# One program block instead of four with barriers between them, folded weights moved behind the row transforms, and a quarter of one down projection moved behind the next images' row transforms

## The chip, the cores and the metric

The kernel runs on the eight cores of one Trainium2 chip, four cores on each of two dies. Every core does the same program on four images of its own; nothing passes between cores. A core has five engines that run unsynchronized and wait for each other through semaphores: PE (TensorE, matmuls into PSUM), DVE (VectorE), ACT (ScalarE), POOL (GpSimd) and SP, which here only issues DMAs. The metric is the device time of the slowest core in microseconds.

## The reference, cut to what matters

Two layers act on images of 56 x 56 pixels with 64 channels, 32 images in all, float32:

```python
x = x + depthwise_conv3x3(x, kernel with its centre set to 0)
# AFNO: layer norm, 2-d real FFT, a block-diagonal two-layer MLP on the spectrum, soft shrink, inverse FFT
x = x + afno(ln(x, n1)) ;  x = ln(x, n2)
# Galerkin attention: q, k, v, layer norm of k and v per head, kv = k^T v / N, out = q kv, output projection
x = x + galerkin(x) ;  x = ln(x, n3)
h = gelu(x @ w_up.T + b_up)          # 64 -> 512
x = x + h @ w_down.T + b_down        # 512 -> 64
```

## The kernel before, in words

**Tiling.** A core treats its four images as two pairs. A pair stands with 2 x 64 channels on the 128 partitions, so one chunk of eight image rows is a tile of 128 x 448, and there are seven chunks. The FFT is done as matmuls: a transform along the rows (29 frequencies), a transpose, a transform along the columns; the spectrum is cut into four quarters of 7, 7, 7 and 8 frequencies.

**Stages.** A prologue loads the weights and the first pair, does the convolution (rows 0 to 31 on PE with results moved into place by 16 DMAs of SP at L593, the rest on DVE), the first layer norm, the row transforms (`rows_dft`, L662, seven groups in the order 4, 5, 6, 0, 1, 2, 3) with a copy of each group to SBUF by ACT (`spectrum_copy`, L736), and products of weights that fold norms and biases into later matmuls (`folded_weights`, L683 to L691, eight products on PE into PSUM banks 4 and 7; ACT copies three of the results, DVE one, L874).

Then each pair runs: transposes of the row spectrum ("ZT", L914, eight groups, 29 transposes, into PSUM banks 0 to 7, copied by ACT and DVE in turns at L1182 and L1334), the column transform ("DH", L921), copies to SBUF (L1190, L1344), a move across partitions by four DMAs for each quarter (L902: two images times real and imaginary part), layer one and layer two of the spectral MLP (L938, L953; eight steps, a quarter and an image `b` each), shrink, the inverse transforms, the second norm, attention, the third norm, and up projection, GELU and down projection in seven chunks (L1117, L1317, L1131), with the output sums on DVE (L1521) and four stores by SP (L907).

**The overlap of pair 0 with pair 1.** During pair 0, SP loads the next pair (`xin`, L894); its convolution is done on POOL (L1578, L1580, a multiply and an add for each of eight taps) and DVE; its first norm runs inside the last chunks of the up projection; and its row transforms (`row_transform`, L558, on PE, after the norm on DVE at L546, with copies by ACT at L565) stand at the end of pair 0, behind the last down projection.

**What sets the order.** The order on each engine is written out by hand: an engine's instructions run in program order, and each cross-engine dependency is a semaphore wait. Four program blocks follow one another: the prologue (from L581), pair 0, pair 1 (from L889) and a last one in which SP waits for the stores (L1613). Each block ends with a barrier of all engines. Between blocks stands a second barrier that also clears all semaphores (L876, L1610):

```python
        nc.all_engine_barrier(sems_to_clear=all_sems)          # L876, again L1610 for each pair
```

The first MLP layer waits for all four moves of a quarter before its first step (L930), where the four moves, in the order `b` outside and real/imaginary inside, add to one semaphore (L902):

```python
                        if b == 0 and sub == 0:
                            pe.wait_ge(m_in[n], 64)
```

Of the kernel before, what the change touches and what calls it, by code (L numbers as in the profile page):

```python
# [20 lines left out]
I32 = mybir.dt.int32  # L21
# [21 lines left out]
P = 128  # L43
# [6 lines left out]
QUARTERS = [(0, 7), (7, 7), (14, 7), (21, 8)]  # L50
KW_JOBS = [j for k, n in QUARTERS for j in ((k, 4), (k + 4, n - 4))]
# [193 lines left out]
def build(nc, x, out, groups, places):  # L245

    ctx = ExitStack()
    with ctx:
# [6 lines left out]
        def sem(name):  # L255
# [74 lines left out]
        first_in, mid_in, top_in, low_in, prep_in, kept_in, x1_in = (  # L330
            sem(n) for n in ("first_in", "mid_in", "top_in", "low_in", "prep_in", "kept_in", "x1_in"))
        diag_out, conv_mm, conv_act, tap_out, conv_pool = (
            sem(n) for n in ("diag_out", "conv_mm", "conv_act", "tap_out", "conv_pool"))
        eps_set, w_mm, w_act, w_sel, w_sign, w_fold_mm = (
            sem(n) for n in ("eps_set", "w_mm", "w_act", "w_sel", "w_sign", "w_fold_mm"))

        ones_out = sem("ones_out")
        x_in, conv_done = sem("x_in"), sem("conv_done")
        ln1_mm, ln1_out, ln1_sq, ln1_sum, ln1_std, ln1_rstd, x_norm = (
            sem(n) for n in ("ln1_mm", "ln1_out", "ln1_sq", "ln1_sum", "ln1_std", "ln1_rstd", "x_norm"))  # L340

        dw_mm, dw_out, dc_in, zw_ready, zt_mm, zt_act, zt_dve, dh_mm, f_act, f_dve = (
            sem(n) for n in ("dw_mm", "dw_out", "dc_in", "zw_ready", "zt_mm", "zt_act", "zt_dve", "dh_mm", "f_act", "f_dve"))
        v_dve, v_pool = sem("v_dve"), sem("v_pool")
        m_in = [sem(f"m_in{n}") for n in range(len(QUARTERS))]

        l1_mm, relu_act, relu_dve, l2_mm, over_out, spec_out = (
            sem(n) for n in ("l1_mm", "relu_act", "relu_dve", "l2_mm", "over_out", "spec_out"))
        st_mm, st_act, st_dve, ih_mm, v_out, vt_mm, vt_act, vt_dve, iw_mm, x2_out = (
            sem(n) for n in ("st_mm", "st_act", "st_dve", "ih_mm", "v_out", "vt_mm", "vt_act", "vt_dve", "iw_mm", "x2_out"))  # L350

        ln2_mm, ln2_sq, ln2_sum, ln2_std, ln2_rstd, ln2_out, x3_mm, x3_out = (
            sem(n) for n in ("ln2_mm", "ln2_sq", "ln2_sum", "ln2_std", "ln2_rstd", "ln2_out", "x3_mm", "x3_out"))
        kv_mm, kc_out, kv_sqd, kv_summed, kv_stdd, kv_rstdd, k_hat, kv_acc = (
            sem(n) for n in ("kv_mm", "kc_out", "kv_sqd", "kv_summed", "kv_stdd", "kv_rstdd", "k_hat", "kv_acc"))
        kvt_ready, kv_chain, t1_mm, t1_out, mix_mm, mix_ready = (
            sem(n) for n in ("kvt_ready", "kv_chain", "t1_mm", "t1_out", "mix_mm", "mix_ready"))

        x4_mm, x4_kept, ln3_sq, ln3_sum, ln3_guess, ln3_rstd, ln3_out = (
            sem(n) for n in ("x4_mm", "x4_kept", "ln3_sq", "ln3_sum", "ln3_guess", "ln3_rstd", "ln3_out"))  # L360
        ut_mm, u_act, u_dve, up_mm, gelu_out, down_mm, res_out, o_out = (
            sem(n) for n in ("ut_mm", "u_act", "u_dve", "up_mm", "gelu_out", "down_mm", "res_out", "o_out"))
        all_sems = range(sems[0].num, sems[-1].num + 1)
        assert len(all_sems) == len(sems)
# [1272 lines left out]
```

## Time and profile before

| | |
|---|---|
| three runs | 372.41, 375.4 and 376.88 us, median 375.4 us |
| the profiled execution | 376.26 us, span of its slowest core (core 1) 374.5 us |
| spans of cores 0 to 7 | 370.0, 374.5, 370.5, 369.2, 369.7, 368.0, 367.8, 370.4 us |
| mean granted clock of cores 0 to 7 | 0.991, 0.986, 1.000, 0.995, 1.000, 0.995, 1.000, 0.995 |
| core 1, busy share of the span | PE 92%, DVE 64%, ACT 59%, POOL 23% |

The span runs from the first to the last instruction of a core. The profiled execution took 1.8 us more than the longest span. The granted clock is the share of TensorE's full clock that the chip granted; 1.00 is 2.4 GHz and 0.50 is 1.2 GHz. Between brackets at the end of a row stands how long the engine had been idle before it and what released it. A PE row counts two instructions for each float32 matmul. PEq and SPq are the instruction queues of PE and SP: barriers, waits and DMA issues stand there.

### The profile page before, as it was taken

How to read it: one execution, taken by the hardware profiler on the slowest of the kernel's cores; microseconds unless marked ns; L12 is line 12 of the kernel's file. 1: busy time of each engine (PE TensorE's matmuls, PEld its weight loads, DVE VectorE, ACT ScalarE, POOL GpSimd, SP SyncE). 2: the span in 40 equal slices, each digit the busy share in tenths (PEclk: the TensorE clock that was granted, in tenths of full speed). 3: DMA queues.
4: the chain of work that ended last, by engine and by line, in shares of the span. 5: the costliest groups of instructions: out<-in, count | busy, mean ns of one | idle time of the engine just before them, and what ended most of it. 6: DMA issues, size and time to landing. Idle time of an engine off the chain costs nothing. (4 is left out here: it accounts for less than half of the span.)

```text
span 374.5 us, 7295 instructions; the slowest of 8 cores (367.8 to 374.5 us)
## 1 busy us (share of the span) xinstructions
PE 344.3 (92%) x2842; PEld 222.7 (59%) x2842; DVE 239.4 (64%) x436; ACT 219.2 (59%) x456; POOL 87.6 (23%) x103
## 2 busy tenths in 40 slices
PE   0899799999998998999989798999999899899996
PEld 0589762248996885434545792324999688444342
DVE  3967348875687958998366344787568795842211
ACT  1177548761369949656455533786136994876462
POOL 2100079992003821334200000000000481101000
PEclk9999999999999999999999996999999999999999
DMA  7612362000000000001010025000000000000111
GB/s 187 231 28 76 136 164 55 0 2 2 2 0 1 4 2 0 0 2 74 2 50 25 26 54 126 0 2 2 2 2 1 1 2 2 0 0 0 76 49 51
DMA packets 5522, 13.43 MB, mean 36 GB/s; under 512 B 1008, under 2 KB 4336, under 8 KB 5232
## 3 DMA queue, kind: packets, MB, share of 16 engines
q1 hardware_dynamic: 5488, 12.96, 11.9%
q8 instruction: 23, 0.38, 0.4%
q14 instruction: 11, 0.09, 0.1%
HBM read 5.50 MB, written 3.21 MB: 23 GB/s over the span
## 5 line engine op out<-in xcount | busy, mean ns | idle before, releaser
L1317 ACT ACTIVATE big<-ps,up_b 128x448 f32<-128x448 f32 x112 | 61.3, 650 | 36.7 <-PE ps L1117 36.6
L1117 PE MATMUL ps<-u_sb,up_w 64*128 64x448 f32 x224 | 50.2, 559 | 2.6 <-ACT u_sb L1297 2.1
L1359 DVE TENSOR_SCALAR big<-ps,kept_w 128x392 f32<-128x392 f32 (+1 forms) x64 | 38.0, 636 | 15.9 <-PE ps L938 15.3
L1201 ACT ACTIVATE big<-ps,kept_w 128x392 f32<-128x392 f32 (+1 forms) x64 | 35.0, 598 | 19.9 <-PE ps L938 18.5
L1131 PE MATMUL ps<-big,kept_w 128*64 128x448 f32 x224 | 45.6, 546 | 0.0
L1117 PEld LDWEIGHTS ps<-u_sb,up_w 64*128 64x128 f32 x224 | 21.1, 186 | 29.4 <-issue 18.6
L1604 POOL TENSOR_SCALAR ostage<-u_sb,first_w,y_b 128x448 f32<-128x448 f32 x14 | 18.8, 1340 | 81.1 <-DVE u_sb L1514 57.3
L938 PE MATMUL ps<-parts,l_w 32*128 32x392 f32 (+1 forms) x256 | 34.8, 571 | 2.4 <-DMA parts<-parts 2.4
L494 DVE SCALAR_TENSOR_TENSOR x<-xin,first_w,x 128x880 f32<-128x880 f32 (+7 forms) x21 | 30.4, 1447 | 0.5
L1021 PE MATMUL ps<-kv_w,flat 128*112 128x256 f32 x112 | 29.3, 383 | 1.1 <-ACT flat L1269 1.1
L953 PE MATMUL ps<-big,kept_w 128*32 128x392 f32 (+1 forms) x256 | 29.8, 539 | 0.0
L1584 POOL MEMSET tk<- 112x8 f32 x14 | 1.6, 112 | 118.5 <-PE ps L1044 118.5
L1131 PEld LDWEIGHTS ps<-big,kept_w 128*64 128x64 f32 x224 | 14.6, 136 | 22.4 <-issue 16.5
L1578 POOL TENSOR_SCALAR tap_p<-xin,first_w 128x880 f32<-128x880 f32 (+3 forms) x8 | 19.6, 2450 | 30.4 <-DMA xin<-in_x_dram 29.7
L938 PEld LDWEIGHTS ps<-parts,l_w 32*128 32x128 f32 x256 | 12.3, 191 | 24.0 <-ACT big L1201 17.0
L1594 POOL TENSOR_TENSOR khat<-big,kv_rstd 112x256 f32<-112x256 f32 x28 | 18.0, 646 | 27.7 <-DVE kv_rstd L1419 26.8
L498 DVE TENSOR_REDUCE ln_sum<-sq 112x8 f32<-112x512 f32 x28 | 18.9, 680 | 6.7 <-ACT sq L1262 4.9
L1521 DVE TENSOR_TENSOR ostage<-ps,ostage 128x448 f32<-128x448 f32 x14 | 8.7, 622 | 19.7 <-PE ps L1131 19.4
L630 PE MATMUL ps<-xin,ostage 32*32 32x440 f32 (+3 forms) x288 | 11.2, 670 | 10.6 <-DMA xin<-in_x_dram 10.6
L1246 ACT ACTIVATE big<-ps 112x512 f32<-112x512 f32 x28 | 20.7, 738 | 0.0
L1021 PEld LDWEIGHTS ps<-kv_w,flat 128*112 128x112 f32 x112 | 17.7, 176 | 4.9 <-ACT flat L1269 2.4
L1238 ACT ACTIVATE big<-ps 112x512 f32<-112x512 f32 x28 | 20.5, 731 | 0.0
(156 smaller groups left out, 635.4 us busy)
## 6 DMA issues: line engine op xcount, KB each, us to landing
parts<-parts SPq DMA_DIRECT2D x24, 98.0 KB, 2.2
xin<-in_x_dram SPq DMA_DIRECT2D x1, 1568.0 KB, 7.9
big<-in_prep_dram SPq DMA_DIRECT2D x1, 1345.0 KB, 12.9
out_dram<-ostage SPq DMA_DIRECT2D x2, 672.0 KB, 3.2
x<-parts SPq DMA_DIRECT2D x16, 56.0 KB, 2.0
parts<-parts SPq DMA_DIRECT2D x8, 112.0 KB, 2.3
out_dram<-ostage SPq DMA_DIRECT2D x2, 448.0 KB, 2.6
out_dram<-ostage SPq DMA_DIRECT2D x4, 224.0 KB, 2.0
```

Of the source, the lines that this page charges most:

```text
L494: dve.scalar_tensor_tensor(to, src, tap_weight(i, row), before, ALU.mult, ALU.add).then_inc(conv_done, 1)
L938: pe.matmul(bank(job % 6, cols), l1_w[rows, sub * P:(sub + 1) * P], f_mov[rows, b, quarter(n)], start=True, stop=True).then_inc(l1_mm, 1)
L953: mm = pe.matmul(ps[32 * q:32 * q + 32, 6 + step % 2, 0:cols], wt["w_l2"][:, c * 32:(c + 1) * 32], f_hid[:, step % 2, j, 0:cols], start=(h ...
L1021: mm = pe.matmul(ps[0:T2, t % 6, s * 2 * P:(s + 1) * 2 * P], x3[:, at:at + T2], kv_w[:, :], start=True, stop=True)
L1117: pe.matmul(bank(banks[job], CH), up_w[rows, u * P:(u + 1) * P], u_sb[rows, c % U_SLOTS, :], start=True, stop=True).then_inc(up_mm, 1)
L1131: mm = pe.matmul(ps[b * C:(b + 1) * C, down_banks[c], 0:CH], wt["w_down"][:, u * C:(u + 1) * C], m_hid[:, c % 2, 2 * u + b, :], start=(u = ...
L1201: act.activation(f_hid[:, step % 2, c, 0:cols], bank(job % 6, cols), ACT.Relu, bias=wt["b_l1"][:, CHUNK_OF[c]:CHUNK_OF[c] + 1]).then_inc(r ...
L1238: act.activation(kv_sq[0:T2, t % 4, :], bank(t % 6, BANK, T2), ACT.Square, scale=DH ** -0.5)\
L1246: act.activation(kc[0:T2, t % 6, :], bank(t % 6, BANK, T2), ACT.Copy).then_inc(kc_out, 1)
L1317: act.activation(m_hid[:, c % 2, j, :], bank(banks[job], CH), ACT.Gelu, bias=up_b[:, j // 2:j // 2 + 1]).then_inc(gelu_out, 1)
L1359: dve.tensor_scalar(f_hid[:, step % 2, c, 0:cols], bank(job % 6, cols), wt["b_l1"][:, CHUNK_OF[c]:CHUNK_OF[c] + 1], 0.0, ALU.add, ALU.max)\
L1578: pool.tensor_scalar(product, src, tap_weight(t, rows[0]), None, ALU.mult).then_inc(tap_out, 1)
```

## The change

All four blocks become one. The prologue's code is cut into functions of one engine each (`first_tensor` and so on), each pair's likewise (`pair_tensor` and so on), and each engine runs the three pieces one after the other. Waits that counted from zero in each pair now count on (`groups_done`, `jobs_done`, `steps_done`), or use a semaphore for each pair. What the barriers ordered is now waited for at the place that needs it:

- ZT waits for all seven spectrum copies; for pair 1, ZT group 1 waits for the last output of pair 0 (its PSUM bank is the one of that down projection); for pair 0, group 4 waits for the copies of the folded weights. ZT's groups go in the order 0, 2, 1, 3, ...
- the column transform of pair 0 waits for the 16 moves of the prologue (`x1_in`) and the last group of weights.
- The load of the next pair waits for the convolution that reads the same tile, where it stood behind the barrier.
- The clearing barrier stands once, at the very end, behind SP's wait for the last store.

Three steps are moved besides. The folded weights' products stand behind all seven row transforms of the prologue, and DVE, not ACT, copies their four results. The last of the four pieces of pair 0's last down projection stands behind the seven row transforms of pair 1. And each quarter's moves have one semaphore for each image `b`, so that a step of layer one waits for its own image's two moves. ACT's sign change of the second layer's weights stands earlier in the prologue.

```diff
+ZT_ORDER = (0, 2, 1, 3, 4, 5, 6, 7)
...
-                for i in range(3):
-                    rows_dft(i)
-                folded_weights()
-                for i in range(3, 7):
-                    rows_dft(i)
+            for i in range(7):
+                rows_dft(i)
+            folded_weights()
...
-        nc.all_engine_barrier(sems_to_clear=all_sems)
...
+            dve.wait_ge(w_fold_mm, 1)
+            dve.tensor_copy(kv_w[:, :], ps[:, FOLD_BANK, 0:2 * P])
+            dve.tensor_copy(gc[:, :], ps[:, FOLD_BANK, 2 * P:3 * P])
+            dve.tensor_copy(wo_v[:, :], ps[:, FOLD_BANK, 3 * P:4 * P])
+            dve.scalar_tensor_tensor(wq_g[:, :], wt["k_image_first"][:, :], qb[:, :], ps[:, PREP_BANK, 0:P], ALU.mult, ALU.add)\
+               .then_inc(fold_out, 1)
...
+                if not final:
+                    sp.wait_ge(conv_mm, 1)
+                    sp.wait_ge(conv_done, len(DVE_ROWS) * len(TAPS))
+                    sp.dma_start(xin[:, :], x[pair + 1, :, :]).then_inc(x_in, 16)
...
+                            sp.dma_start(*moved(b, ri, quarter(n))).then_inc(m_in[n][b], 16)
...
+                pe.wait_ge(spectrum_copied, NT // 4)
+                for g in ZT_ORDER:
+                    first, n = KW_JOBS[g]
+                    if pair > 0 and g == DOWN_BANKS[False][NCH - 1]:
+                        pe.wait_ge(o_out, groups_done)
+                    if pair == 0 and g == FOLD_BANK:
+                        pe.wait_ge(fold_out, 1)
...
+                if pair == 0:
+                    pe.wait_ge(kept_in, 16)
+                    pe.wait_ge(x1_in, 256)
...
+                    if sub == 0:
+                        pe.wait_ge(m_in[n][b], 32 * (pair + 1))
...
+                for u in range(UC if final else UC - 1):
+                    down(NCH - 1, u)
+                if not final:
+                    pe.wait_ge(gelu_out, NCH * 2 * UC)
+                    pe.wait_ge(o_out, groups_done + LN1_FROM)
+                    for g in range(NT // 4):
+                        row_transform(pe, g)
+                    down(NCH - 1, UC - 1)
```

**PE at the end of the prologue.** Before (L662 row transforms, L683 to L691 folded weights, L914 ZT):

```order
L687 MATMUL ps<-first_w,big 128x128
L688 MATMUL ps<-big 128x128
L689 MATMUL ps<-big 128x128
L691 MATMUL ps<-big 128x128
L662 MATMUL ps<-first_w,tk 128x116 x16
L581 UNCONDITIONAL_BRANCH
L909 UNCONDITIONAL_BRANCH
L914 MATMUL ps<-first_w,flat 112x128 x29
```

Now (L556 row transforms, L577 to L585 folded weights, L908 ZT):

```order
L538 MATMUL ps<-big,parts 112x128 x64
L556 MATMUL ps<-first_w,tk 128x116 x28
L577 MATMUL ps<-big 128x256
L578 MATMUL ps<-big 128x128
L579 MATMUL ps<-big 128x128
L580 MATMUL ps<-first_w,big 128x128
L581 MATMUL ps<-first_w,big 128x128
L582 MATMUL ps<-big 128x128
L583 MATMUL ps<-big 128x128
L585 MATMUL ps<-big 128x128
L908 MATMUL ps<-first_w,flat 112x128 x29
```

The eight products stand between the last row transform and the first transpose, where the two branches of the block ends stood.

**PE between the pairs, with the semaphores it waits for.** Before (L558 row transforms of pair 1, L914 ZT, L921 DH):

```order
L558 MATMUL ps<-first_w,tk 128x116 [waits dw_out,x_norm]
L558 MATMUL ps<-first_w,tk 128x116 x3
L889 UNCONDITIONAL_BRANCH
L909 UNCONDITIONAL_BRANCH [waits barrier_Pool_Activation_PE_DVE_SP_release]
L914 MATMUL ps<-first_w,flat 112x128 x29
L921 MATMUL ps<-kept_w,tk 128x112 [waits zt_act]
```

Now (L865 row transforms, L1128 down projection, L908 ZT, L918 DH):

```order
L865 MATMUL ps<-first_w,tk 128x116 [waits next_dw_out,next_norm]
L865 MATMUL ps<-first_w,tk 128x116 x3
L1128 MATMUL ps<-big,kept_w 64x448 [waits gelu_out_0]
L1128 MATMUL ps<-big,kept_w 64x448
L908 MATMUL ps<-first_w,flat 112x128 [waits next_dw_out]
L908 MATMUL ps<-first_w,flat 112x128 x7
L908 MATMUL ps<-first_w,flat 112x128 [waits o_out]
L908 MATMUL ps<-first_w,flat 112x128 x20
L918 MATMUL ps<-kept_w,tk 128x112 [waits zt_act_1]
```

Two matmuls of the down projection stand behind the row transforms; the barrier's wait became one for the copies and, eight transposes later, one for the output sum.

**SP at the end of the prologue.** Before (L593 the 16 moves into place, L894 the next pair's load, L902 the first quarter's moves):

```order
L593 DMA x_0<-parts 32x448 [waits conv_act]
L593 DMA x_0<-parts 32x448 x3
L581 UNCONDITIONAL_BRANCH [waits x1_in]
L890 UNCONDITIONAL_BRANCH [waits barrier_Pool_Activation_PE_DVE_SP_release]
L894 DMA xin<-in_x_dram 128x3136
L902 DMA parts<-parts 64x392 [waits f_dve,f_act]
```

Now (L489, L883 and L891 in the same places):

```order
L489 DMA x_0<-parts 32x448 [waits conv_act]
L489 DMA x_0<-parts 32x448 x3
L883 DMA xin<-in_x_dram 128x3136 [waits conv_done,conv_mm]
L891 DMA parts<-parts 64x392 [waits f_dve_0,f_act_0]
L891 DMA parts<-parts 64x392 x3
```

The next pair's load follows the last of the 16 moves at once, without the wait for their landing and the barrier.

## Rows read from the trace of the kernel before

**Rows 1.** The cores: span and mean granted clock.

```profile
core 1: 374.5 us, clock 0.986
core 2: 370.5 us, clock 1.000
```

**Rows 2.** Timeline of core 1 (start, us busy, engine, line), end of the prologue.

```profile
33.37 0.61 PE L683 MATMUL ps<-big 128*128 128x256 f32 x2
...
35.38 3.73 PE L662 MATMUL ps<-first_w,tk 112*128 112x116 f32 x32
...
36.49 0.69 DVE L841 TENSOR_TENSOR tk<-ps,ln_rstd 112x512 f32<-112x512 f32 x1
...
37.10 0.34 DVE L874 SCALAR_TENSOR_TENSOR wq_g<-big,qb,ps 128x128 f32<-128x128 f32 x1
...
41.29 3.35 PE L914 MATMUL ps<-first_w,flat 128*112 128x128 f32 x29 [2.19 <-PEq L876]
```

**Rows 3.** Timeline of core 1, from pair 0 to pair 1.

```profile
199.80 4.73 PE L1131 MATMUL ps<-big,kept_w 128*64 128x448 f32 x24
...
203.58 4.30 DVE L546 TENSOR_TENSOR tk<-tk,ln_rstd 112x512 f32<-112x512 f32 x7
...
204.47 6.51 PE L558 MATMUL ps<-first_w,tk 112*128 112x116 f32 x56
...
211.01 0.65 ACT L565 ACTIVATE flat<-ps,first_w 128x464 f32<-128x464 f32 x1 [0.23 <-PE ps L558]
212.90 5.02 PE L914 MATMUL ps<-first_w,flat 128*112 128x128 f32 x29 [1.93 <-PEq L1610]
```

**Rows 4.** Stretch of core 1: length, busy time of each engine, granted clock, DMA.

```profile
215.00:217.00 2.00, 2.00 (x12) 1.99 (x11) 0.59 (x2) 1.03 (x2) 0.00 (x0) 0.50 0.00 0
```

**Rows 5.** Timeline of core 1: layer one's start in pair 0 and pair 1.

```profile
51.91 2.60 PE L938 MATMUL ps<-parts,l_w 32*128 32x392 f32 x16 [0.80 <-DMA parts<-parts]
...
57.77 0.86 PE L953 MATMUL ps<-big,kept_w 128*32 128x392 f32 x8
...
225.94 3.35 PE L938 MATMUL ps<-parts,l_w 32*128 32x392 f32 x16 [1.56 <-DMA parts<-parts]
...
234.78 0.87 PE L953 MATMUL ps<-big,kept_w 128*32 128x392 f32 x8
```

**Rows 6.** The chain that ended last, core 1: start, us, what.

```profile
221.86 4.04 DMA parts<-parts
```

**Rows 7.** Timeline of core 2, PE: layer one's start in both pairs.

```profile
52.22 1.26 PE L938 MATMUL ps<-parts,l_w 32*128 32x392 f32 x10 [0.69 <-DMA parts<-parts]
...
224.37 2.19 PE L938 MATMUL ps<-parts,l_w 32*128 32x392 f32 x13 [1.43 <-DMA parts<-parts]
```

**Rows 8.** DMA issues, core 1: KB each, median us from issue to landing.

```profile
parts<-parts SPq DMA_DIRECT2D x24, 98.0 KB, 2.2
xin<-in_x_dram SPq DMA_DIRECT2D x1, 1568.0 KB, 7.9
big<-in_prep_dram SPq DMA_DIRECT2D x1, 1345.0 KB, 12.9
```

**Rows 9.** Source line L1610, core 1: ns min/median/max, first and last start.

```profile
L1610 SPq DRAIN  x2: 7/7/7, 211.9 to 372.8; - x2
...
L1610 SPq EVENT_SEMAPHORE  x2: 17/17/17, 212.8 to 373.7; - x2
```

**Rows 10.** Timeline of core 1, SP: the 16 moves of the prologue.

```profile
24.30 11.02 SPq L593 DMA_DIRECT2D x<-parts  x16
```

**Rows 11.** Timeline of core 1, POOL: the first tap, pair 0.

```profile
49.23 2.54 POOL L1578 TENSOR_SCALAR tap_p<-xin,first_w 128x896 f32<-128x896 f32 x1 [29.66 <-DMA xin<-in_x_dram]
```

**Rows 12.** Timeline of core 7: a tap of POOL and layer one's start, pair 0.

```profile
50.31 2.07 POOL L1580 TENSOR_TENSOR x<-xin,tap_p 128x896 f32<-128x896 f32 x1
...
50.69 3.25 PE L938 MATMUL ps<-parts,l_w 32*128 32x392 f32 x16 [0.44 <-DMA parts<-parts]
```

**Rows 13.** Source line L1348, core 7: ns min/median/max, first and last start.

```profile
L1348 DVE TENSOR_SCALAR flat<-flat,dc_b x2: 241/922/1603, 50.8 to 224.3; 128x56 f32<-128x56 f32 x2
```

More of the change, by code:

```diff
@@ L345, in build @@
[L345 to L353, printed above, removed]
@@ L361, in build @@
[L361 to L364, printed above, removed]
+        first_in, mid_in, top_in, low_in, prep_in, kept_in, x1_in = (sem(n) for n in (
+            "first_in", "mid_in", "top_in", "low_in", "prep_in", "kept_in", "x1_in"))
+        diag_out, conv_mm, conv_act, conv_done, eps_set, cols_out = (sem(n) for n in (
+            "diag_out", "conv_mm", "conv_act", "conv_done", "eps_set", "cols_out"))
@@ L579, in conv_place, with first_sync @@
             return parts[:, r * CH:(r + 1) * CH]
+        def first_sync(sp):
+            sp.dma_start(group_sb["first"][:, :], groups["first"]).then_inc(first_in, 16)
+            for row, n, arrived in X_PARTS:
+                at = slice(row * W, (row + n) * W)
+                sp.dma_start(xin[:, at], x[0, :, at]).then_inc(arrived, 16)
+            sp.dma_start(group_sb["prep"][:, :], groups["prep"]).then_inc(prep_in, 16)
+            sp.dma_start(group_sb["kept"][:, :], groups["kept"]).then_inc(kept_in, 16)
+            for r in range(4):
+                sp.wait_ge(conv_act, r + 1)
+                for c in range(4):
+                    sp.dma_start(x1_of[0][32 * r:32 * r + 32, c * CH:(c + 1) * CH], conv_place(r)[32 * c:32 * c + 32, :])\
+                      .then_inc(x1_in, 16)
@@ L581, in build @@
+        programs = [pair_programs(pair) for pair in range(PAIRS)]
+        all_sems = range(sems[0].num, sems[-1].num + 1)
+        assert len(all_sems) == len(sems)
         with nc.Block() as block:
@@ L595, in _ @@
-                sp.wait_ge(x1_in, 256)
+                first_sync(sp)
+                for pair_sync, _, _, _, _ in programs:
+                    pair_sync(sp)
+                sp.wait_ge(stored, 16 * PAIRS * len(STORES))
+            @block.tensor
+            def _(pe):
+                first_tensor(pe)
+                for _, pair_tensor, _, _, _ in programs:
+                    pair_tensor(pe)
+            @block.scalar
+            def _(act):
+                first_scalar(act)
+                for _, _, pair_scalar, _, _ in programs:
+                    pair_scalar(act)
@@ L597, in _ @@
+            @block.vector
+            def _(dve):
+                first_vector(dve)
+                for _, _, _, pair_vector, _ in programs:
+                    pair_vector(dve)
             @block.gpsimd
             def _(pool):
[L599 to L603 removed]
@@ L1613, in build @@
-        with nc.Block() as block:
-            @block.sync
-            def _(sp):
-                sp.wait_ge(stored, 16 * PAIRS * len(STORES))
+                first_gpsimd(pool)
+                for _, _, _, _, pair_gpsimd in programs:
+                    pair_gpsimd(pool)
+        nc.all_engine_barrier(sems_to_clear=all_sems)
 def kernel(**inputs):
```

1826 lines of the change are left out of this document (899 added, 927 removed).

## The prediction

> **What bounds the kernel now.** I read the cores first: core 1 sets the time, and beside it only core 2 matters, the slowest of those whose granted clock never fell [rows 1]. The profiled execution took 376.26 us, 1.8 more than core 1's span of 374.5; the median of the three runs, 375.4, is 0.9 lower. I make the sum against the profiled execution and compare with the median at the end.
>
> PE is busy 92% of core 1's span, so a gain must come out of PE's idle time, or out of time in which PE is busy at half clock. I therefore went to the timeline where the change works and looked in PE's rows for idle times and for rows longer than their like.
>
> - *End of the prologue* [rows 2]. The row transforms end at 35.38 + 3.73 = 39.11; the transposes ZT start at 41.29, 2.19 idle, released by the barrier.
> - *Between the pairs* [rows 3]. The row transforms end at 204.47 + 6.51 = 210.98, the last copy at 211.66, ZT starts at 212.90, 1.93 idle before it, again the barrier. These 29 transposes then take 5.02 us; the same 29 took 3.35 in the prologue's row [rows 2]. A stretch inside them has PE busy throughout and a granted clock of 0.50, that is 1.2 GHz [rows 4]. So this idle time costs core 1 a second time, 5.02 - 3.35 = 1.7 us.
> - *Layer one's start* [rows 5]. In pair 0 PE stands 0.80 for the moves, in pair 1 1.56. From start to layer two it is 57.77 - 51.91 = 5.86 in pair 0, but 234.78 - 225.94 = 8.84 in pair 1: another 3.0 us at half clock. The chain has the late move, 4.04 us [rows 6], where the median move lands in 2.2 [rows 8]. Core 2 has the same gaps, 0.69 and 1.43, with no fall of the clock [rows 7].
>
> **The change part by part**, for core 1.
>
> *Prologue, barrier gone and folded weights moved.* The eight products take 35.38 - 33.37 = 2.01 us [rows 2]. Without them in their midst the row transforms follow the norm on DVE, whose last group ends at 36.49 + 0.69 = 37.18; one group of PE is 3.73/4 = 0.93, so they end at about 38.3 with 0.2 for the handover (estimate). The products fill PE to 40.3, and cover the last spectrum copy (0.65, [rows 3]). ZT starts at 40.3, where it was 41.29: -0.9, rounded down. At best the whole 2.19 goes; at worst nothing. DVE's four copies of the products start only at 40.3, and are now queued ahead of its own ZT copies: 0.34 each [rows 2], the widest twice that, 1.7 in all, to 42.0. ZT's group 4 waits for them; 14 transposes stand ahead of it, 14 x 3.35/29 = 1.6 us, to 41.9. So I take 0; between 0 and 1.2 if the copies have to wait for a slot on DVE.
>
> *The waits for the 16 moves and the kept weights* stand before the column transform, at 40.3 + 3.35 = 43.7. SP issues its last move at 24.30 + 11.02 = 35.3 [rows 10], and with 2.2 of landing it is there at 37.5. Price 0; rival three says when not. ACT's sign change and its lost copies lie in ACT's idle time: 0.
>
> *Moves waited for by image, pair 0.* The first image's two moves are issued two issues before the last two, so they are there when the column transform ends: -0.8. Bounds: 0 and 0.8.
>
> *Pair boundary.* The last quarter of the down projection's last chunk is 4.73/6 = 0.79 [rows 3]: PE has finished the rest 0.79 earlier, at 203.74. The first norm ends at 203.58 + 4.30/7 = 204.2 [rows 3], 0.45 of PE idle and new. The row transforms then end at 204.2 + 6.51 = 210.7, the down piece covers the copy (0.65) to 211.5, and ZT starts there, not at 212.90: -1.3 with 0.1 for the handover. ZT's second wait, for the output sum, has the first eight transposes as cover. Bounds: 0, and the 1.93 in full.
>
> *Clock at the boundary.* No fall without the long idle time before ZT: -1.7.
>
> *Moves by image, pair 1:* -1.6 of idle and -3.0 of half clock behind it; bounds 0 and those.
>
> *End.* The clearing barrier stands now behind the wait for the last store, where it ran beside it. From drain to release it took 373.7 - 372.8 = 0.9 [rows 9]: +0.9, bounds 0 and 0.9.
>
> *POOL's earlier taps.* SP loads the next pair right after the 16 moves, at 35.3, without the wait for their landing and the barrier; with 7.9 us from issue to landing [rows 8] the taps start at 43.2, where they started at 49.23 [rows 11]. They run beside DVE from the column transform on. One DVE instruction suffers from that: core 7 shows L1348 begin inside a tap and end with it, 50.83 + 1.60 = 52.43 against 50.31 + 2.07 = 52.38 [rows 12, 13]; undisturbed it takes 0.24. The first step's relus are queued behind it on DVE, and layer one's sixth product waits for their banks. On core 1 it escaped by luck, starting where one tap ended and the next hadn't begun; now a tap is always under way. Of a tap of 2.07 to 2.54 it meets half on average: 1.2, less the 0.2 it takes anyway: +1.0, bounds 0 and 2.2.
>
> In the Trainium skill, "SBUF — State Buffer", section "Who interferes with whom", DVE and GpSimd share one pair of ports, held exclusively for the whole instruction, and whoever comes second blocks fully; core 7's row agrees, with 1.60 for 0.24. By that rule the hold could be a whole tap, which is rival two's end and not the sum's.
>
> Sum for core 1: 374.5 - 0.9 - 0.8 - 1.3 - 1.7 - 1.6 - 3.0 + 0.9 + 1.0 = 367.1. For core 2, which had no clock to win back: 370.5 - 0.9 - 0.7 - 1.3 - 1.4 + 0.9 + 1.0 = 368.1. Core 2 then sets the time: 368.1 + 1.8 = **369.9 us**, 1.5% under the median. Most of what core 1 gains is lost behind core 2.
>
> **The rivals.**
>
> *One: the clock still falls somewhere on the slowest core.* For it: 0.45 of new idle before the first row transform, and any hold on DVE makes PE idle later. Against: no idle time of PE shorter than core 1's 1.56 is followed by a fall in these rows; 1.43 on core 2 is not [rows 7]. Price: one fall at 1.7 [rows 3] gives 371.6, at 3.0 [rows 5] 372.9.
>
> *Two: POOL holds DVE for a whole tap.* The hold is 2.5 less 0.3, not 1.0: +1.2; PE then idles long enough for a fall of 3.0 behind it: 369.9 + 1.2 + 3.0 = 374.1. Against: it takes a worst phase on the slowest core.
>
> *Three: the early load delays the last of the 16 moves* (slower). All 128 x 3136 of it are now under way together with the last moves. The row for it is `big`'s load, of like size, 12.9 us to landing [rows 8]: if the last move lands only then, it is there at 35.3 + 12.9 = 48.2, the column transform stands 48.2 - 43.7 = 4.5 us, and the clock falls behind it, 3.0: 377.4, slower than before. It decides from the point at which the last move lands after 43.7. Against: 8.4 us of slack, and the moves are issued first. Should a fall follow in more places than one, it would pass the 1% bound.
>
> *Four: the barriers go and nothing comes of it*, as the change puts other waits in their place (the folded products stand in front of ZT; the row transforms wait for the norm): core 2 370.5 - 0.7 - 1.4 + 0.9 + 1.0 = 369.4, and with 0.9 for the wait for the folded copies, inside its bounds of 0 to 1.2, 370.3: 372.1.
>
> **How the numbers follow.** The forecast has 0.64; its own range is 367.5 to 371.2: down if the hold is 0 (-1.0) and the prologue's 2.19 goes in full (-1.3), 367.6; up if the hold is 2.2 (+1.2), 371.1. Rival one has 0.14, rival four 0.10, two and three 0.06 each. The range is 367.5 to 372.3: it takes in the forecast, rival four and rival one's lower price, and leaves out 0.06 + 0.06 + 0.02 for the rest of rival one, and some 0.05 for the ends. What a measurement can tell from no change is about 1% of 375.4, 3.8 us: faster means under 371.6. The whole of the forecast and 0.06 of rival one lie under it: 0.70. Same: 0.08 of rival one, 0.10 of four, 0.06 of two, 0.02 of three: 0.26. Slower by over 1%, above 379.2: 0.04 of rival three.
>
> **What would show it.** *Barriers:* PE's idle before ZT under 0.3 in both places, ZT at about 40.3, and 3.35 us long in pair 1. *Images:* layer one follows the column transform within 0.3 in both pairs, no row of 5.86's like grows to 8.84. *Load:* first tap at about 43. *Hold:* L1348 between 0.24 and 2.5 on DVE in pair 0, and PE's idle time among the first products of layer one grown by as much. *End:* the drain behind the last store's wait, 0.9 longer. *Spans:* all eight within about 2 us and clocks at 1.000. The prediction is wrong if a granted clock under 0.99 stays on the slowest core, if PE stands at the column transform for the 16 moves, or if ZT stands for the folded copies over 1 us.

## The result, and the profile after

Over 21 executions each the change took 369.66 us in the median, the kernel before 375.4; the ratio is 0.9898, with a 95% interval of 0.9867 to 0.9928. The prediction was 369.9. Executions in which a whole die ran at a lower clock (three of the change's 21) are left out of what follows, and on the chip of three later runs, where cores 4 to 7 had a lower clock in the kernel before too, only cores 0 to 3 are read. Of the change's other 18 executions 13 took 368.37 to 369.97 us and five 372.47 to 373.70. In each of these five one core has a granted clock of 0.990 and stands 2 to 5 us behind the next. The profiled one is of the five: 373.12 us.

The cores of that execution (the rows that answer to [rows 1]):

```profile
core 1: 366.0 us, clock 0.999
core 2: 365.4 us, clock 0.999
...
core 6: 371.0 us, clock 0.990
```

Core 6 sets the time; the other seven take 365.4 to 366.8 us. Between the longest span and the time lie 2.1 us, where it was 1.8.

**End of the prologue**, timeline of core 1 (start, us busy, engine, line), answering to [rows 2]:

```profile
34.87 2.04 PE L556 MATMUL ps<-first_w,tk 112*128 112x116 f32 x16 [0.28 <-DVE tk L723]
...
36.75 0.61 PE L577 MATMUL ps<-big 128*128 128x256 f32 x2
...
38.75 3.33 PE L908 MATMUL ps<-first_w,flat 128*112 128x128 f32 x29
38.95 0.42 DVE L756 COPY kv_w<-ps 128x256 f32<-128x256 f32 x1 [3.30 <-PE ps L585]
...
41.92 1.27 PE L918 MATMUL ps<-kept_w,tk 112*128 112x112 f32 x10
```

The 2.19 us before ZT are gone. The row transforms do wait for DVE's norm (0.28); the eight products follow at once and ZT follows them. DVE copies the products from 38.95 on, and ZT does not stand for them; nor does the column transform stand for the 16 moves.

**Between the pairs**, same view, answering to [rows 3]:

```profile
202.24 6.48 PE L865 MATMUL ps<-first_w,tk 112*128 112x116 f32 x56 [0.62 <-DVE tk L853]
...
208.65 0.97 PE L1128 MATMUL ps<-big,kept_w 128*64 128x448 f32 x4
208.75 0.65 ACT L872 ACTIVATE flat<-ps,first_w 128x464 f32<-128x464 f32 x1 [0.24 <-PE ps L865]
...
209.55 3.38 PE L908 MATMUL ps<-first_w,flat 128*112 128x128 f32 x29
```

The down projection's last piece runs beside the last copy, and ZT, 3.38 us long here and on all eight cores, is at full clock.

**Layer one of pair 0, core 6**, with POOL and DVE:

```profile
49.40 2.52 PE L935 MATMUL ps<-parts,l_w 32*128 32x392 f32 x14
...
49.73 2.06 POOL L1577 TENSOR_TENSOR x<-x,tap_p 128x880 f32<-128x880 f32 x1
50.04 1.78 DVE L1346 TENSOR_SCALAR flat<-flat,dc_b 128x56 f32<-128x56 f32 x1
...
52.41 0.29 PEld L935 LDWEIGHTS ps<-parts,l_w 32*128 32x128 f32 x2 [1.13 <-DVE big L1357]
52.41 1.39 PE L935 MATMUL ps<-parts,l_w 32*128 32x392 f32 x2 [0.50 <-DVE big L1357]
53.73 1.53 PE L950 MATMUL ps<-big,kept_w 128*32 128x392 f32 x8
```

L1346 (L1348 before) starts inside a tap and ends with it. The relus stand behind it on DVE, and PE stands 0.50 us for them. That 0.50 runs from a modelled end of the matmul before; the weight load of the same matmuls (PEld) stands 1.13, and the loss is larger still: from layer one's first product to layer two's it is 53.73 - 49.40 = 4.33 us, where a core without a hold takes 2.53. From then on PE's rows have nearly twice their length: L950 takes 1.53 where core 1 has 0.86. The stretch behind it (columns: length; busy us and instructions of PE, PEld, DVE, ACT, POOL; granted clock; DMA share; GB/s):

```profile
53.00:55.00 2.00, 2.00 (x10) 0.20 (x8) 1.05 (x2) 0.00 (x0) 1.92 (x2) 0.50 0.70 161
```

PE is busy throughout at 1.2 GHz. Core 1 has almost the same hold, by source line (ns min/median/max), and almost the same wait, in the timeline, and no fall:

```profile
L1346 DVE TENSOR_SCALAR flat<-flat,dc_b x2: 241/1000/1760, 49.1 to 220.0; 128x56 f32<-128x56 f32 x2
```

```profile
51.46 0.92 PE L935 MATMUL ps<-parts,l_w 32*128 32x392 f32 x2 [0.47 <-DVE big L1357]
```

**The end, core 1**, by source line, answering to [rows 9]:

```profile
L1613 SPq COMPARE_BRANCH  x1: 33/33/33, 364.3 to 364.3; - x1
...
L1645 POOLq DRAIN  x1: 41/41/41, 364.6 to 364.6; - x1
...
L1645 POOLq EVENT_SEMAPHORE_RANGE_CLEAR  x1: 744/744/744, 365.1 to 365.1; - x1
L1645 SPq EVENT_SEMAPHORE  x1: 17/17/17, 365.9 to 365.9; - x1
```

At 364.3 SP has waited out the last store; the block's end and the clearing barrier, of which the clearing alone is 0.744 us, follow it one after the other.

The eight cores of both profiled executions by stage, in us. "First row transform" is L662 before and L556 in the change, "second" L558 and L865. Each number is worked out from the start or end of PE's rows on each core; a single one is the mean of the eight.

| stage on PE | before | change | predicted step | measured step |
|---|---|---|---|---|
| first row transform to ZT, pair 0 | 10.70 | 9.68 | -0.9 | -1.02 |
| ZT, pair 0 | 5.0 on cores 0 and 5, 3.35 on six | 3.33 | none | -1.7 on two cores |
| idle between column transform and layer one, pair 0 | 0.13 to 0.86, mean 0.6 | none | -0.7, -0.8 | -0.6 |
| layer one, pair 0, to second row transform | 152.5, core 7 153.1 | 152.4 on four cores, 153.4 to 153.8 on three, 156.9 on core 6 | +1.0 | 0; +0.9 to +1.3; +4.4 |
| second row transform to ZT | 8.43 | 7.31 | -1.3 | -1.12 |
| ZT, pair 1 | 5.02 on four cores, 3.35 on four | 3.38 | -1.7 on core 1 | -1.6 on four cores |
| idle before layer one, pair 1 | 1.43 to 1.56 on cores 1, 2, 4 | none | -1.4, -1.6 | -1.5 on three cores |
| layer one, pair 1, to last down product | 142.4 to 142.5, core 1 145.5 | 142.2 | -3.0 on core 1 | -3.3 on core 1, -0.3 elsewhere |
| last down product to the span's end | 3.58 | 5.04 (4.48 to 5.38) | +0.9 | +1.46 |
| time less longest span | 1.8 | 2.1 | none | +0.3 to +0.4 |

The first row transform starts between 28.4 and 31.0 us in both kernels, a different core late in each execution. From there to the last down product every core that meets no hold and no fall takes the same time, so that this start, and the tail, which differs by 0.9 us between cores, pick the slowest core of an undisturbed execution.

### The profile page after: what moved, and what is told of

It reads as the page before. It is cut to its first block, busy times and chain, and to the rows that moved or that the text cites. A ratio compares the mean times of both kernels' runs of the same rounds, so it can differ in the third digit from the quotient of the medians.

```text
span 371.0 us, 7248 instructions; the slowest of 8 cores (365.4 to 371.0 us)
## 1 busy us (share of the span) xinstructions
PE 343.9 (93%) x2842; PEld 221.4 (60%) x2842; DVE 241.6 (65%) x439; ACT 217.9 (59%) x453; POOL 87.5 (24%) x103
## 4 chain that ended last, share of the span: by engine, by line
PE 71%; ACT 12%; DVE 8%; issue 4%; DMA 2%; POOL 2%; SPq 0%; ACTq 0%; POOLq 0%; DVEq 0%
PE ps L1114 10%; PE ps L1128 10%; PE ps L935 8%; PE ps L950 7%; PE ps L918 3%; PE ps L1041 3%; PE ps L1049 3%; PE ps L997 3%; PE ps L524 3%; DMA xin<-in_x_dram 2%; ACT big L1235 2%; PE ps L1008 2%; ACT big L1243 2%; PE ps L865 2%; PE ps L908 2%
## 5 line engine op out<-in xcount | busy, mean ns | idle before, releaser
L1128 PE MATMUL ps<-big,kept_w 128*64 128x448 f32 x224 | 45.9, 547 | 0.0
L935 PE MATMUL ps<-parts,l_w 32*128 32x392 f32 (+1 forms) x256 | 35.8, 574 | 0.5 <-DVE big L1357 0.5
L950 PE MATMUL ps<-big,kept_w 128*32 128x392 f32 (+1 forms) x256 | 29.8, 538 | 0.0
L1128 PEld LDWEIGHTS ps<-big,kept_w 128*64 128x64 f32 x224 | 14.6, 136 | 22.0 <-issue 16.0
```

The lines of the kernel that those rows point to most:

```text
L935: pe.matmul(bank(job % 6, cols), l1_w[rows, sub * P:(sub + 1) * P], f_mov[rows, b, quarter(n)], start=True, stop=True).then_inc(l1_mm, 1)
L950: mm = pe.matmul(ps[32 * q:32 * q + 32, 6 + step % 2, 0:cols], wt["w_l2"][:, c * 32:(c + 1) * 32], f_hid[:, step % 2, j, 0:cols], start=(h ...
L1128: mm = pe.matmul(ps[b * C:(b + 1) * C, down_banks[c], 0:CH], wt["w_down"][:, u * C:(u + 1) * C], m_hid[:, c % 2, 2 * u + b, :], start=(u = ...
```

## The experiments

My theory: the gain is the moves by image, then the barriers' idle time; the loss is the serial tail, and the hold of one DVE instruction by POOL's taps, behind which the clock falls on some core in one execution out of four. The rivals are in the expectations.

**Take the hold away.** L1346 is needed only by DVE itself, far later, so it can stand anywhere in between.

```diff
-                dve.wait_ge(zt_mm, steps_done + 1)
-                dve.tensor_scalar(zw[:, 0, :, 0], zw[:, 0, :, 0], dc_b[:, :], None, ALU.add).then_inc(zw_ready, 1)
...
                 for g in range(3, 8, 2):
                     spectrum_copies(g)
+                dve.wait_ge(zt_mm, steps_done + 1)
+                dve.tensor_scalar(zw[:, 0, :, 0], zw[:, 0, :, 0], dc_b[:, :], None, ALU.add).then_inc(zw_ready, 1)
                 dve.wait_ge(zw_ready, pair + 1)
```

> The change, with the one DVE instruction that POOL's taps hold (L1346) moved on DVE behind the spectrum copies; nothing else differs. Theory 'hold': the hold on this instruction is what makes PE wait in layer one of pair 0, and what the clock falls behind on one core of some executions. Then from layer one's start to the row transforms of pair 1 every core takes 152.4 to 152.5 us (in the changed kernel's profile 152.4 to 153.8, on core 6 156.9), no core has a clock of 0.990, the times of 372 to 374 us that 5 of 18 executions of the change show are gone, and the median is 368.6 us. Rival 'the clock falls by itself': the stage gets 0 to 1.3 us shorter, but executions with one core at 0.990 and 372 to 374 us stay, about one in four, and the median is 369.3.

Timeline of core 6, PE:

```profile
48.78 2.60 PE L935 MATMUL ps<-parts,l_w 32*128 32x392 f32 x16
51.31 0.87 PE L950 MATMUL ps<-big,kept_w 128*32 128x392 f32 x8
```

Layer one runs through. The stage takes 152.40 to 152.46 on all eight cores: the hold is what cost the 1 us. The five comparable executions took 368.98 to 369.56 with no core under 0.995. Five executions are few where five of 18 had a fall, but with the four runs below that move L1346 too (products put back, quarter in front, barrier alone, best together) there are 35, and none took over 371.25. The two large falls that a trace shows, on core 6 above and on core 4 of the run with the tail opened below (hold 1.63, PE's wait 0.35), stand right behind the hold. So the large falls stood behind it; a smaller one, in the best run below, came without. The median, 369.47, is 0.9 over the expected 368.6: the late starts (up to 30.9 us) still pick the slowest core.

**Another way round: load the next pair later**, so that no tap runs yet when L1346 comes.

```diff
                     sp.wait_ge(conv_done, len(DVE_ROWS) * len(TAPS))
+                    sp.wait_ge(zt_mm, 8)
                     sp.dma_start(xin[:, :], x[pair + 1, :, :]).then_inc(x_in, 16)
```

> The change, but SP issues the next pair's load only when the last transposes ZT of pair 0 are done (at about 43 us instead of 35); L1346 stays where the change has it. Theory 'hold by earlier taps': the load lands at about 50.5, behind L1346, which then takes 0.24 us on all cores; from layer one to pair 1's row transforms every core takes 152.4, and executions of 372 to 374 us are gone: median about 369.3. Rival 'the load is what must be early': its packets now run beside the first quarters' moves, PE stands for them 0.1 to 0.8 us at the first steps of layer one, and the median is 369.7 to 370.5.

This run and two below are read from cores 0 to 3. Core 1 (L1347 is L1346 here, L936 layer one): by source line, PE in the timeline, and a stretch; between them the load among the DMA issues (KB, us to landing) on the page, which is core 5's (core 1 has 10.6):

```profile
L1347 DVE TENSOR_SCALAR flat<-flat,dc_b x2: 243/244/244, 49.7 to 227.4; 128x56 f32<-128x56 f32 x2
```

```profile
53.96 4.10 PE L936 MATMUL ps<-parts,l_w 32*128 32x392 f32 x16 [4.79 <-DMA parts<-parts]
```

```profile
xin<-in_x_dram SPq DMA_DIRECT2D x1, 1568.0 KB, 10.4
```

```profile
54.00:56.00 2.00, 2.00 (x10) 1.15 (x12) 0.29 (x1) 0.33 (x1) 2.00 (x1) 0.50 0.98 269
```

L1346 is free, as the theory said (0.24 on cores 0 to 3). But the time is 378.68, slower than before (ratio 1.0098, 1.0065 to 1.0130). Neither expectation had the size: with the load issued just ahead of the first quarter's moves, PE stands 2.3 to 4.8 us for them, and its clock is at 0.50 for 7 to 10 us. On core 1 the load is issued at 42.81 and lands at 53.4; PE starts layer one at 53.96. The early load is thus worth more than the hold it causes, against a load at this place; no place in between was tried. This is the mechanism of the prediction's rival three at another place: a large load ahead of small moves that PE waits for.

**The moves by image, taken back and done alone.** Taken back in the change:

```diff
-                    if sub == 0:
-                        pe.wait_ge(m_in[n][b], 32 * (pair + 1))
+                    if b == 0 and sub == 0:
+                        pe.wait_ge(m_in[n][0], 32 * (pair + 1))
+                        pe.wait_ge(m_in[n][1], 32 * (pair + 1))
```

> The change, but the first step of a quarter waits for all four moves again, as in the kernel before. Theory 'images': PE stands 0.1 to 0.9 us before layer one in pair 0 on every core, and about 1.5 us in pair 1 on two or three of the eight; the median rises by 1 to 2 us to 370.5 to 371.5, more where the clock falls behind the 1.5 us. Rival 'moves hidden': in the one block the moves start earlier against the column transform, PE stands under 0.1 us in both places, and the median stays within 0.5 of 369.5.

Core 0, timeline, pair 0 and pair 1 (L936 is layer one):

```profile
51.10 2.57 PE L936 MATMUL ps<-parts,l_w 32*128 32x392 f32 x16 [0.96 <-issue]
...
220.55 2.60 PE L936 MATMUL ps<-parts,l_w 32*128 32x392 f32 x16
```

In pair 0 all cores stand 0.1 to 1.0 us again (mean 0.57), as the theory had it. In pair 1 of this one traced execution none does: there the theory missed. The median of four executions is 370.57, 0.9 over the change (the kernel before took 375.35 beside this run and 375.4 beside the change).

Done alone in the kernel before:

```diff
-                        if b == 0 and sub == 0:
-                            pe.wait_ge(m_in[n], 64)
+                        if sub == 0:
+                            pe.wait_ge(m_in[n][b], 32)
```

> The kernel before, with one semaphore for each image's moves and nothing else of the change. Theory 'images': layer one follows the column transform within 0.1 us in both pairs on all cores; of the before's gaps 0.1 to 0.9 us go in pair 0, 1.5 in pair 1 on the cores that have them, and with the latter the 3.0 us of half clock behind; the barriers' idle times and the 5.0 us of transposes at half clock stay. The median is 372.5 to 373.5 against 375.4. Rival 'the straggler only moves on': PE stands at the second image's step instead, by the same sum, and the median is within 0.7 us of 375.4.

The median is 371.72, ratio 0.9920 (0.9886 to 0.9955), better than expected. Layer one stands in neither pair; the barriers' idle times stay, and a ZT at half clock on seven of the eight cores, here mostly in pair 0 (core 0):

```profile
40.45 5.02 PE L914 MATMUL ps<-first_w,flat 128*112 128x128 f32 x29 [2.23 <-PEq L876]
...
51.86 2.92 PE L938 MATMUL ps<-parts,l_w 32*128 32x392 f32 x16
```

Of the kernel before's 16 comparable executions beside it 11 took 374.7 us or more; of these ten none took over 372.02. Done alone, the small edit to the waits thus takes 3.6 us off the 375.35 of this chip; taken back in the change, it costs 0.9. What it saves in pair 1 depends on a move that comes late on some cores only, as the next paragraph shows, so no fixed share of the whole gain can be put down to it; that this explains all of the difference is not shown.

**Why pair 1 stands only sometimes.** On cores 1, 2 and 4 of the kernel before the fourth move lands 1.4 to 1.5 us behind the column transform's end, on the other five just ahead of it. The late move goes with a packet on the instruction queue; core 2, just before its column transform ends at 222.94 (queue: packets, MB, share):

```profile
q8 instruction: 1, 0.02, 8.0%
```

> As the run named e7_pair_barrier, but the first step of a quarter waits for all four moves, as in the kernel before: a look at what makes the fourth move late in pair 1. In the kernel before, the three cores that stand about 1.5 us there (1, 2 and 4) are the three on which a packet of 16 KB on the instruction queue starts 0.85 to 1.2 us before the column transform ends; on the other five it starts 0.4 to 0.6 us before its end, and they don't stand. In the run named e2_moves_joint no such packet lies there, and no core stands. In e7_pair_barrier the packet starts 0.8 to 1.2 us before the end on all eight cores. Theory 'fetch': the packet holds up the fourth move, so here most cores stand 1.3 to 1.6 us before layer one of pair 1, and exactly those whose packet starts over 0.8 us ahead of the column transform's end. Rival 'chance of the move itself': none or one to three cores stand, whatever the packet does. In pair 0 all stand 0.1 to 1.0 us under either.

No such packet lay there in this run (one execution, 373.75), on any core, and no core stood in pair 1: it fits the theory without testing it. The landing of the move says more, as it can be read whether or not PE waits for it. In all 13 traces, of 104 cores, the fourth move of pair 1 lands 1.1 to 1.7 us behind the column transform's end on 13, and on these 13 alone the packet starts 0.85 to 1.22 us ahead of that end; elsewhere it starts at most 0.84 ahead, or behind it. Ten of the 13 are in runs that wait by image (six in the barrier run below), and PE stands on none of these: that is what the waits by image save. Packet and late move go together without exception; that the one causes the other is likely and not shown, as no run moves the packet alone. In the Trainium skill, "Runtime: NRT & Kernel Launch", section "Instruction fetch mechanics", an engine's instructions are refilled in blocks of 16 KiB by a DMA queue of its own, mostly hidden; the packets here have that size (16384 bytes), and on the three cores that stood, if they are the cause, they were not hidden.

**The end.** The clearing barrier ahead of the wait for the last store:

```diff
-                sp.wait_ge(stored, 16 * PAIRS * len(STORES))
...
         nc.all_engine_barrier(sems_to_clear=all_sems)
+        with nc.Block() as block:
+            @block.sync
+            def _(sp):
+                sp.wait_ge(stored, 16 * PAIRS * len(STORES))
```

> The change, with the clearing barrier ahead of the wait for the last store, and that wait in a last block of its own, as in the kernel before. Theory 'serial tail': from the last down product to the span's end takes 3.0 to 4.3 us, mean 3.6, as before, where the change has 4.5 to 5.4, mean 5.05; the time falls by 1.4 us, to a median of 368.0. Rival 'the last block costs what the barrier costs': its own end adds a barrier, the tail stays over 4.6, and the median within 0.5 us of 369.5.

Core 1 by source line:

```profile
L1644 POOLq EVENT_SEMAPHORE_RANGE_CLEAR  x1: 748/748/748, 362.4 to 362.4; - x1
...
L1646 SPq COMPARE_BRANCH  x1: 33/33/33, 364.2 to 364.2; - x1
```

The clearing runs while the store is under way. The tail is 3.3 to 4.3 us, mean 3.88, 1.16 less than the change, and between span and time lie 1.86 instead of 2.15. Two executions took 367.26 and 367.89, two 371.24 and 371.46: the hold is still in this kernel, and each of the latter has one core at 0.991. The median of four, 369.57, is the middle of two kinds and says little; the stage says it.

**The folded products put back** (with L1346 moved, as in all that follow):

```diff
-            for i in range(7):
-                rows_dft(i)
-            folded_weights()
+            for i in range(3):
+                rows_dft(i)
+            folded_weights()
+            for i in range(3, 7):
+                rows_dft(i)
```

> The change with L1346 moved as in the run named e1_dc_later, and the folded products put back behind the third row transform, where the kernel before had them; DVE still copies all four results. Theory 'cover': the products behind the row transforms are what covers the norm's end and the last spectrum copy; put back, row transforms and products take 8.5 us in a row and the last copy and its handover 0.9 lie open: from the first row transform to ZT 9.4 us, 0.3 less than the change's 9.68, with 0.9 of idle time before ZT. Rival, as the prediction's step had it (the move is worth the 0.9 it was priced at): 10.3 or more. Time within 0.5 us of e1_dc_later.

Timeline of core 1 (L910 is ZT):

```profile
33.82 3.73 PE L556 MATMUL ps<-first_w,tk 112*128 112x116 f32 x32
38.28 3.38 PE L910 MATMUL ps<-first_w,flat 128*112 128x128 f32 x29 [0.74 <-ACT flat L629]
```

9.24 us on all cores, 0.44 less than with the products behind: the theory, and a little more. Put back, they no longer cover the copy, 0.74 lies open, but the row transforms no longer wait for DVE's norm. So the barrier's going, with all four copies on DVE, is worth 1.46 here (10.70 to 9.24), and moving the products gives 0.44 of it away. The median of ten executions is 369.62, as expected within 0.5 us; three of the ten took 370.74 to 371.25, each with a core at 0.995 that takes 368.6 to 369.1 us; what held these cores is open.

**The down projection's last quarter put back in front:**

```diff
-                for u in range(UC if final else UC - 1):
+                for u in range(UC):
                     down(NCH - 1, u)
...
                         row_transform(pe, g)
-                    down(NCH - 1, UC - 1)
```

> The change with L1346 moved as in the run named e1_dc_later, and the last quarter of pair 0's last down projection put back in front of the row transforms of pair 1. Theory 'cover': the quarter (0.79 us) no longer covers the last copy; from layer one of pair 0 to the row transforms 152.4 + 0.4 = 152.8, from these to ZT 7.31 or 7.4, with about 0.9 of idle time before ZT: sum 0.4 to 0.6 more than 152.4 + 7.3. Rival 'it fills the wait for the norm as well there': the sum within 0.1 of the change's. A fall of the clock in ZT would show as 4 to 5 us for it instead of 3.38. Time +0.5 against e1_dc_later, +2 where the clock falls on the slowest core.

Timeline of core 1:

```profile
202.02 6.51 PE L865 MATMUL ps<-first_w,tk 112*128 112x116 f32 x56
209.27 3.38 PE L908 MATMUL ps<-first_w,flat 128*112 128x128 f32 x29 [0.74 <-ACT flat L872]
```

The rival holds: 152.50 + 7.25 = 159.75 against 152.42 + 7.31 = 159.73. In front, the quarter fills the 0.62 that PE else waits for the norm; behind, the 0.74 that it else waits for the last copy. The median of four executions is 368.79. That is 0.8 under the run above on the same chip, though its stages add to 0.44 more: the 0.44 is read from the stages and not seen in the time.

**A barrier alone between the pairs**, nothing cleared: the one block becomes two, prologue and pair 0, then pair 1.

```diff
+        for at in range(PAIRS):
+            if at:
+                nc.all_engine_barrier()
+            with nc.Block() as block:
...
```

> The change with L1346 moved as in the run named e1_dc_later, in two blocks with the end of the first and a barrier of all engines between the pairs; nothing is cleared there. Theory 'barrier': PE stands 1.4 to 1.9 us before ZT of pair 1 (every engine's drain, the last output sum and the store's issue, two barriers), so row transforms to ZT take 8.7 to 9.2 instead of 7.31, and on one to five of the eight cores ZT then takes 4 to 5 us instead of 3.38, as the clock falls: the time rises by 1.5 to 3.5 us over e1_dc_later. Rival 'only the clearing cost': PE's idle under 0.8, ZT 3.38 on all cores, time +0.6 at most.

Timeline of core 1, and of core 2 of the run above that has joint waits besides:

```profile
210.81 3.35 PE L908 MATMUL ps<-first_w,flat 128*112 128x128 f32 x29 [1.78 <-PEq L1613]
```

```profile
211.36 5.02 PE L908 MATMUL ps<-first_w,flat 128*112 128x128 f32 x29 [1.81 <-PEq L1614]
```

The idle time is there without the clearing, 1.8 us, and the stage takes 9.18 instead of 7.31. Against the run with the down quarter in front, on the same chip, the median rises by 370.54 - 368.79 = 1.75. The clock fell behind it on none of the eight cores here, on core 2 of the four readable ones of the other run, and on four of eight before (core 1 in [rows 3]): it can follow such an idle time and need not.

**What is best together.** L1346 moved, the tail opened, the products put back:

> The change with three edits: L1346 behind the spectrum copies, the clearing barrier ahead of the wait for the last store, and the folded products back behind the third of the seven row transforms. If the three are independent, the stages add: layer one to the row transforms of pair 1 152.4 us on every core, the tail 3.9 instead of 5.2 with another 0.3 gone outside the span, and row transforms to ZT 9.4 instead of 9.7: 369.5 - 1.3 - 0.3 - 0.3 = 367.6, with no execution above 369.5 from a clock at 0.99. If the slowest core's start (its row transforms begin at 28.4 to 30.9) sets the time, whatever is saved behind it, the saving still holds on every core, as all stages behind the start are of equal length; a saving under 1 us would say that these edits get in each other's way.

The median is 367.81 us, ratio 0.9856 (0.9812 to 0.9900), the six executions 367.12 to 368.56: 1.8 under the products-back run on the same chip, whose tail was 5.26 and is 3.91. It is faster than the kernel before, which took 374.29 on this chip. The change itself was not run beside it; its 369.66 (ratio 0.9898) stands against a kernel before of 375.4, and the two intervals overlap, so that a gain over the change is likely and not shown. That no clock would fall was a miss. Core 3, timeline (L1116 up, L1130 down projection) and stretch:

```profile
157.08 1.02 PE L1116 MATMUL ps<-u_sb,up_w 64*128 64x448 f32 x2 [0.38 <-DVE ostage L1519]
...
158.56 4.92 PE L1130 MATMUL ps<-big,kept_w 128*64 128x448 f32 x16
```

```profile
159.00:161.00 2.00, 2.00 (x8) 0.73 (x6) 2.00 (x3) 0.00 (x0) 0.94 (x1) 0.50 0.04 8
```

The clock fell behind an idle time of 0.38 us that the other seven cores have too (0.37 to 0.38) and keep their clock, and that no edit touches; it costs core 3 1.7 us.

**The same with the products left behind**, to see whether the 0.74 is paid back:

> The change with L1346 behind the spectrum copies and the clearing barrier ahead of the wait for the last store, and the folded products left where the change has them, behind all row transforms. Against the run named e8_best (367.8), which differs only in the folded products: theory 'sum of stages': 9.68 instead of 9.24 from the row transforms to ZT, so 368.2. Rival 'the 0.74 us of idle time before ZT, which the products fill, is paid back later by a fall of the clock': e8_best loses that 0.4 again on the slowest core, and this run is 367.8 or less.

Inconclusive as to its question. The four comparable executions took 368.87 to 370.74, with cores 4 to 7 the slowest in each; against the kernel before, each on its own chip, the ratio is 0.9857, and 0.9856 for the run above: the time does not separate the two. Cores 0 to 3:

```profile
core 0: 365.6 us, clock 0.998
core 1: 364.5 us, clock 0.998
core 2: 365.0 us, clock 0.998
core 3: 365.0 us, clock 1.000
```

Their stages are 9.68, 152.4, 7.31 and 142.1 us, and no clock fell before the tail: the stages do add, and in them 0.44 separates the two. Whether a fall pays back the 0.74, as the rival has it, stays open.

## Why the prediction was right, and where it was not

- *The mechanism* was right in the main: idle time of PE at the barriers and before layer one, and the half clock behind it. The prologue came to -1.02 (forecast -0.9), the boundary to -1.12 (-1.3), layer one's start to -0.6 and -1.5 (-0.7 and -1.4), the clock at the boundary to -1.6 (-1.7).
- *The 0.9 of the prologue* was priced right as a whole and explained wrong: the barrier's going gives 1.46 by the stages, and moving the products costs 0.44, which the sum had hidden by treating the two as one edit.
- *The down quarter* was priced as cover for the copy; taking it back costs 0.02. It only swaps one wait for another.
- *The tail* was mis-sized: +0.9, measured +1.46 and another 0.3 to 0.4 outside the span. The 0.9 was the barrier that ran beside the store; the clearing alone grew from 0.562 to 0.744 us, and the block's end comes ahead of it.
- *The hold* was right in place, and on DVE as a mean: L1346 took 0.24 to 1.78 us, 0.9 over its 0.24 in the mean of eight cores. Wrong was to hand all of it on to PE: a hold of up to 0.85 cost PE nothing (four cores), and 1.44 or more cost 0.9 to 1.3, or a fall. A tap's row is under way on all eight cores, as forecast, but need not hold: core 2's L1346 lies within one and took 0.24.
- *Rival two* was underrated, at 0.06 and 374.1 us: a hold of 1.78 and 0.50 us of idle were enough on core 6, and five executions of 18 took 372.5 to 373.7, past the range's end of 372.3 and with the slowest core's clock at the 0.99 that was named as a sign of being wrong. It needs no worst phase on the slowest core; with eight cores one of them is often enough.
- *The clock.* "No idle time of PE shorter than core 1's 1.56 is followed by a fall" held for the rows of before alone: 0.50, 0.38 and 0.35 were. Longer idle times often passed without a fall: 1.8 on all eight cores of the barrier run.
- *Pair 1's late move* was read as what joint waits cost. Joint waits without it cost nothing there; the move is late where an instruction packet starts early enough, and whether that is the cause is open.
- *The other rivals.* One's fall came, but through the hold, as rival two had it, and not at the boundary; three and four did not come: PE stands neither for the 16 moves nor for the folded copies. Rival four's sum was off besides: 370.5 - 0.7 - 1.4 + 0.9 + 1.0 is 370.3 and not 369.4, so that with its 0.9 it gives 371.2 and a time of 373.0, outside the range that was said to take it in.

Core 2, on which the forecast stood, shows how the total could still agree: forecast 368.1, measured 365.4. Of the 2.7, 1.8 is its earlier start (29.17 instead of 31.01), 1.0 the hold that it escaped, the rest small, less 0.5 for the tail. The time is set by whichever core starts late or is held. In the 13 undisturbed executions the longest span is 366.1 to 367.8, under the 368.1, and 2.1 to 2.3 us come on top of it, over the 1.8. That the median met 369.9 within 0.3 is therefore partly luck: what the forecast had too much (the hold and the late start on core 2) and too little (the tail and the time outside the span, 0.9 together) cancel.

The hold itself agrees with the Trainium skill, "SBUF — State Buffer", section "Who interferes with whom", in one more point: a DVE instruction with at most one input in SBUF, outside its two-port modes, does not contend with GpSimd. The relus of core 2, which read their tile from PSUM, take the same 621 ns beside the taps (43 to 80 us) and without them (212 to 250 us):

```profile
L1357 DVE TENSOR_SCALAR big<-ps,kept_w 128x392 f32<-128x392 f32 x24 | 13.9, 621 | 3.9 <-PE ps L935 3.6
```

## What to carry to other kernels

Let each wait name the transfers that its instruction reads, and no more: here that edit alone took 3.6 us off the kernel before, and a move that lands late then costs nothing, where its image comes second. When a barrier goes, ask what its delay had kept apart: the next load and an engine's work start earlier, and an instruction far down another queue may meet them; one that nobody waits for soon can simply stand later. Price edits that go together one by one, as a stage's gain of 1.46 can hide a loss of 0.44, and then look whether the time shows it too.

## What the runs showed that was not expected

A fall of the granted clock to 0.50 followed 0.35, 0.38 and 0.50 us of idle time, on one core each (0.98 to 1.13 by the weight loads beside these matmuls), while seven others with the same 0.38, and eight with 1.8 us, kept 1.00; on eight cores such a fall set the time in five of the change's 18 executions. With a load of 1568 KB issued just ahead of moves of 98 KB, PE stood 2.3 to 4.8 us for these; with the load issued 8 us earlier it stood for none. A move of 98 KB landed 1.1 to 1.7 us too late for the column transform's end on just the 13 of 104 cores where a packet of 16 KB on the instruction queue started 0.85 us or more ahead of that end. And clearing the semaphores is serial work on POOL, 0.56 to 0.75 us, that a store still under way can hide.
